# Three moves in the prologue of a hyperbolic attention kernel: the second batch's log map, head 0's query and shift rows, and the exponential's table

## The chip, the cores and the metric

The kernel runs on one core of one Trainium2 chip, as one launch. The metric is device time in microseconds (us), as the median over runs. Beside it stands one profiled execution, whose trace is read here. Engines are named as the profile names them: PE is TensorE's matmul side and PEld its weight loads, DVE is VectorE, ACT is ScalarE, POOL is GpSimd, SP is SyncE, and SPq is SyncE's own queue of DMA issues.

## The reference

The input x has 2 batches of 2048 tokens with 256 numbers each. The block is

```python
x = x + layernorm(attention(layernorm(x)))
x = x + layernorm(channel_mix(layernorm(x)))
```

and attention is hyperbolic: tokens are taken to a tangent space by a log map, projected to 16 heads of 16 dimensions, and each head's dimension 0 is recomputed from the others.

```python
def _log_map(x, y):
    y = _project(y)                       # clip to +-8, dim 0 = sqrt(1 + sum of squares + EPS)
    xy = jnp.minimum(_inner(x, y)[..., None], -(1.0 + EPS))
    d = jnp.maximum(jnp.arccosh(jnp.maximum(-xy, 1.0 + EPS)), 0.001)
    direc = y + xy * x
    dn = jnp.sqrt(jnp.maximum(_inner(direc, direc), EPS))[..., None]
    return d * direc / (dn + EPS)

v = _log_map(mu, x)
q, k = proj_h(v @ Wq.T), proj_h(v @ Wk.T)   # clip to +-5, dim 0 = sqrt(1 + sum of squares + EPS)
vv = heads(v @ Wv.T)
sc = (-q[..., :1] @ k[..., :1].T + q[..., 1:] @ k[..., 1:].T) / dh ** 0.5
out = softmax(sc) @ vv
return _project(_exp_map(mu, out @ Wo.T))
```

The channel mix has three products of 256 by 256 with a sigmoid gate and a squared ReLU.

## The kernel before

Each engine has an order of work written out by hand, and semaphores tie the orders together. Tokens are handled in 8 chunks of 512 (`CHUNKS`, 4 per batch), attention in 32 heads (`HEADS`, 16 per batch) of 2048 queries by 2048 keys.

**The prologue** has three stretches. First, x is normalised for batch 0, and a log map gives each token a factor. The log map (`log_map(b, stage)`, on VectorE from L758, on ScalarE from L479) goes back and forth between the two engines: ScalarE computes a root or logarithm of 128x16 numbers, VectorE works on with it (L775 to L781, L763 to L771), in three stages. VectorE then multiplies tokens by the factor (`to_token`, L802) and TensorE transposes them (`turn`, L1213). Second, for each of chunks 0 to 4 (`EARLY` is 5), TensorE projects the transposed tokens (`project(c, t)`, L1227; t = 0, 1 are the query's halves and 2, 3 the key's) and makes the values (`values`, L1220). VectorE clips each projection (`clip(c, t)`, L810), ScalarE squares it (`make_square`, L502) and rounds it to float16 (`part0`, L507), and GpSimd makes the remainder (`low_part`, L364). When all four squares are there, TensorE sums them over each head (`norms`, L1245), ScalarE takes the root (`make_root`, L522), VectorE scales it to dimension 0 (`scale_dim0`, L816), and ScalarE and GpSimd split it in two float16 parts (`part00`, L528; `low_part0`, L356). Between these steps the engines do the same normalising for batch 1, and in chunk 3 its log map. On ScalarE this log map stands behind chunk 3's square 0 and root of chunk 2, ahead of square 1. On VectorE it stands behind all four clips of chunk 3, and `to_token(4)` follows it.

Third, queries and keys go through DRAM. SyncE writes the parts there (`store`, L234; `store0`, L224, for dimension 0) and reads back head by head (`load_head`, L242 to L250). Head 0 is read chunk by chunk instead (`load_first(c)`, L276 to L282): it waits until all of chunk c is stored, then issues six loads of keys and, last, one of query rows. SyncE's order is: stores of chunk c, with `store0(c - 1)` behind the second of them, then `load_first(c - 1)`; after the last chunk of batch 0 `store0(3)`, `load_first(3)`, the whole of head 1, the stores of chunk 4, `store0(4)`, head 0's shift row, and head 2.

**The shift.** Before a head's scores are made, a bound on them is found for each query: VectorE adds keys in groups of four (`sum_groups`, L871 and L876), TensorE multiplies query rows with these sums (`pair_scores`, L1273), VectorE takes the maxima (`max_pair`, L881), TensorE turns them (L1280), and VectorE writes the shift row (`set_shift`, L888). Two small DMAs place it as one more row of the queries (`place_shift`, L258). The first score product of a head waits for them. For heads 1 to 31 all this lies inside the head before; for head 0 it lies bare in the prologue.

**The heads.** For each of 16 key blocks TensorE makes scores (`scores`, L1379), ScalarE takes the exponentials of 128x1024 numbers at a time (L584), and TensorE weighs the values (`weigh`, L1392). Chunks 5 to 7 are projected in pieces between them. Before its first exponential ScalarE waits for `store0(4)` to have landed, as the probabilities (`probs`) use the memory of `work`, where the dim-0 parts (`parts0`) were. ScalarE's table of functions is changed by a load that is put in automatically wherever the next function needs another table (`ACT_TABLE_LOAD` in the trace).

After the heads come the output projection, the exponential map and the channel mix; the change touches nothing in them.

## Time and profile before

| | us |
|---|---|
| median of 3 runs | 1336.19 |
| lowest and highest run | 1332.15, 1336.5 |
| profiled execution, its own time | 1336.52 |
| span of the profiled execution | 1334.7 |
| granted clock of TensorE, mean over the span | 0.971 |

```profile
span 1334.7 us, 20415 instructions
PE 1192.9 (89%) x7888; PEld 375.6 (28%) x7888; DVE 674.3 (51%) x1209; ACT 1124.5 (84%) x1345; POOL 133.7 (10%) x152
PE   0876799999999999999999999999999999868794
DVE  5675444455444544443344444343333443598987
ACT  2463799999999999999999999999999998647572
PEclk9997799999999999999999999999999999989897
```

The second of these lines gives each engine's busy time, its share of the span and the number of instructions. The four lines of digits cut the span into 40 slices of 33 us: each digit is the busy share in tenths, with 9 for nine tenths or more. In the line PEclk it is the clock that TensorE was granted, in tenths of 2.4 GHz. The prologue is the first four or five slices, the heads run to the 34th or so, and the rest is the tail. Engine times overlap, so a busy share says nothing by itself of what sets the end.

### The profile page before, as it was taken

Reading aid. Unit: us, or ns where it says so; the run is one execution under the profiler, and the core shown is the slowest. Engines: PE = TensorE matmul, PEld = TensorE weight load, DVE = VectorE, ACT = ScalarE, POOL = GpSimd, SP = SyncE. Lnnn points to the kernel's source line nnn. Section 1 sums busy time; section 2 is a strip of 40 time slices with the busy share of each in tenths; the row PEclk is TensorE's granted clock in tenths of the full one; section 3 lists DMA queues with packets and bytes.
Section 4 is the critical chain, followed back from the end, with each engine's and each line's share of the span. In section 5 each row is a group of like instructions: output and inputs, shape, how many; then the busy total and the mean of one; then the engine's idle time right before and its main releaser. Section 6 shows DMA issues by size and latency. Waiting matters only on the chain.

```text
span 1334.7 us, 20415 instructions
## 1 busy us (share of the span) xinstructions
PE 1192.9 (89%) x7888; PEld 375.6 (28%) x7888; DVE 674.3 (51%) x1209; ACT 1124.5 (84%) x1345; POOL 133.7 (10%) x152
## 2 busy tenths in 40 slices
PE   0876799999999999999999999999999999868794
PEld 0442122222222222222222222222222223346563
DVE  5675444455444544443344444343333443598987
ACT  2463799999999999999999999999999998647572
POOL 3233000001000100000000000000000011130113
PEclk9997799999999999999999999999999999989897
DMA  5123111111111111101100000000011000000003
GB/s 183 40 72 85 32 32 32 32 32 34 32 32 32 34 32 31 32 26 27 33 29 29 28 25 24 25 25 25 24 30 32 29 8 1 1 1 1 1 17 110
DMA packets 32668, 45.03 MB, mean 34 GB/s; under 512 B 5121, under 2 KB 24697, under 8 KB 32571
## 3 DMA queue, kind: packets, MB, share of 16 engines
q1 hardware_dynamic: 32571, 43.73, 11.1%
q8 instruction: 62, 1.02, 0.3%
q14 instruction: 35, 0.29, 0.1%
HBM read 31.00 MB, written 12.58 MB: 33 GB/s over the span
## 4 chain that ended last, share of the span: by engine, by line
PE 41%; ACT 24%; issue 19%; DVE 13%; POOL 1%; DMA 1%; SPq 0%; ACTq 0%; DVEq 0%; POOLq 0%
ACT work L584 22%; PE ps L1392 17%; PE ps L1379 11%; PE ps L1220 4%; PE ps L1227 3%; DVE stats L704 3%; PE ps L1295 2%; PE ps L1273 2%; DVE work L1113 1%; PE ps L1400 1%; DVE v_sb L1074 1%; DVE y_sb L1074 1%; DVE v_sb L961 1%; POOL k_three L349 1%; DVE group_max L881 1%
## 5 line engine op out<-in xcount | busy, mean ns | idle before, releaser
L584 ACT ACTIVATE work<-ps 128x1024 f32<-128x1024 f32 x1024 | 972.1, 1023 | 55.8 <-PE ps L1379 52.1
L1392 PE MATMUL ps<-work,v_head 128*32 128x512 f32 x4096 | 548.0, 607 | 0.5 <-ACT work L584 0.5
L1379 PE MATMUL ps<-q_three,k_three 64*128 64x512 f16 x2048 | 397.1, 387 | 38.8 <-ACT work L584 23.8
L881 DVE TENSOR_REDUCE group_max<-ps 128x2 f32<-128x1024 f32 x256 | 312.9, 1225 | 203.3 <-PE ps L1273 203.3
L1379 PEld LDWEIGHTS ps<-q_three,k_three 64*128 64x128 f16 x2048 | 98.1, 93 | 611.8 <-ACT work L584 506.5
L1392 PEld LDWEIGHTS ps<-work,v_head 128*32 128x32 f32 x4096 | 80.7, 108 | 130.7 <-issue 119.6
L970 DVE COPY oT<-ps 128x512 f32<-128x512 f32 x32 | 22.1, 691 | 184.1 <-PE ps L1392 184.1
L1273 PE MATMUL ps<-group_sums,q_three 48*128 48x512 f16 x512 | 99.7, 387 | 9.5 <-DMA q_three<-q_parts 6.0
L1213 PE MATMUL ps<-ident_sb,token 128*128 128x128 f32 x168 | 25.8, 304 | 58.8 <-DVE token L802 42.7
L377 POOL TENSOR_TENSOR v_head<-v_sb,one_col 128x256 f32<-128x256 f32 x32 | 19.6, 614 | 554.4 <-PE ps L1392 554.4
L888 DVE TENSOR_SCALAR shift_row<-ps 16x128 f16<-16x128 f32 x32 | 8.9, 279 | 81.2 <-PE ps L1280 81.2
L1227 PE MATMUL ps<-work,w_kf 128*128 128x512 f32 x64 | 33.3, 669 | 11.2 <-DVE work L1113 11.2
L364 POOL TENSOR_TENSOR parts<-square,parts 120x512 f16<-120x512 f32 x12 | 13.9, 1162 | 285.8 <-DVE parts L832 285.8
L1213 PEld LDWEIGHTS ps<-ident_sb,token 128*128 128x128 f32 x168 | 21.6, 156 | 64.7 <-issue 40.0
L466 ACT ACTIVATE sc_sd<-sc_var,ln_eps 128x16 f32<-128x16 f32 (+2 forms) x9 | 2.7, 303 | 39.0 <-DVE sc_var L720 37.2
L1220 PE MATMUL ps<-w_v,vT 128*128 128x256 f32 x128 | 34.1, 394 | 0.0
L502 ACT ACTIVATE square<-work 120x512 f32<-120x512 f32 x20 | 12.5, 627 | 23.7 <-DVE work L810 23.7
L364 POOL TENSOR_TENSOR parts<-work,parts 120x512 f16<-120x512 f32 x20 | 23.6, 1178 | 79.3 <-ACT parts L507 79.2
L1273 PEld LDWEIGHTS ps<-group_sums,q_three 48*128 48x128 f16 x512 | 24.7, 93 | 23.8 <-issue 11.5
L1220 PE MATMUL ps<-w_o,vT 128*128 128x256 f32 x128 | 31.1, 399 | 0.0
L1113 DVE SCALAR_TENSOR_TENSOR work<-work,mu_sb,v_sb 128x512 f32<-128x512 f32 x32 | 26.0, 875 | 8.6 <-ACT v_sb L632 8.6
L1220 PE MATMUL ps<-w_vf,square 128*128 128x256 f32 x128 | 29.0, 380 | 0.1
(166 smaller groups left out, 864.0 us busy)
## 6 DMA issues: line engine op xcount, KB each, us to landing
k_three<-k_parts SPq DMA_DIRECT2D x62, 128.0 KB
q_three<-q_parts SPq DMA_DIRECT2D x62, 128.0 KB
x_sb<-in_x SPq DMA_DIRECT2D x8, 512.0 KB, 8.7
out<-y_sb SPq DMA_DIRECT2D x8, 512.0 KB, 2.9
k_three<-k_parts SPq DMA_DIRECT2D x62, 64.0 KB
q_parts<-parts SPq DMA_DIRECT2D x16, 240.0 KB, 5.8
k_parts<-parts SPq DMA_DIRECT2D x16, 240.0 KB, 5.7
k_three<-k_parts SPq DMA_DIRECT2D x62, 60.0 KB
```

Source lines behind the costliest of these rows:

```text
L364: nc.gpsimd.tensor_tensor(parts[0:SR, t, 1, :], source[0:SR, t, :], parts[0:SR, t, 0, :], ALU.subtract).then_inc(s_p1, 1)
L584: nc.scalar.activation(probs[:, (g * KB + kb) % PROBS, :].rearrange("p (f a q) -> p f a q", f=2, a=2)[:, :, half, :], ps[:, half * 2:half ...
L704: last = nc.vector.bn_stats(stats[:, c * CB + j, :], src[:, c * CB + j, first:D])
L881: nc.vector.tensor_reduce(group_max[:, g % 2, :, pair], ps[:, bank:bank + 2, :], AX_X, ALU.max).then_inc(s_gmax, 1)
L1074: last = nc.vector.tensor_scalar(dst(j), src[:, blk, :], sc[shift][:, blk:blk + 1], sc[scale][:, blk:blk + 1], ALU.subtract, ALU.mult)
L1113: last = nc.vector.scalar_tensor_tensor(mixed[:, c % 2, w, k, :], xT[:, c % 2, k, 1:CT + 1], mu_sb[:, w, k:k + 1], mix_prev[:, c % 2, w, k ...
L1213: last = nc.tensor.transpose(ps[:, 4 + k, j * P:(j + 1) * P], token[:, par, j, k * P:(k + 1) * P], ident_sb[:, :])
L1220: last = nc.tensor.matmul(ps[:, bank, (j % 2) * D:(j % 2 + 1) * D], left[:, k, j * P:(j + 1) * P], w[:, k, :], start=(k == 0), stop=(k == ...
L1227: last = nc.tensor.matmul(ps[0:rows, bank, :], w[:, k, dt * rows:(dt + 1) * rows], right[:, k, :], start=(k == 0), stop=(k == KT - 1))
L1273: last = nc.tensor.matmul(ps[:, bank + half, :], qT[g % 3][row:row + GROUP_ROWS, pair * P:(pair + 1) * P], group_sums[row:row + GROUP_ROWS ...
L1379: last = nc.tensor.matmul(ps[:, half * 2 + n, :], kT[g % 3][rows, kb * P:(kb + 1) * P], qT[g % 3][rows, half * CT:(half + 1) * CT], start= ...
L1392: last = nc.tensor.matmul(ps[c * VW:(c + 1) * VW, 6 + g % 2, :], v_head[:, g % 2, kb, :], probs[:, (g * KB + kb) % PROBS, c * CT:(c + 1) * ...
```

## The change

On VectorE, batch 1's log map and the tokens of chunk 4 come ahead of clips 2 and 3 of chunk 3 (that is, between its second and its third clip) instead of behind them. Head 0's query rows are no longer loaded by SyncE in `load_first` but by ScalarE, one DMA for each of the four chunks (`load_queries`): chunk 0's rows in chunk 2's round, chunk 1's in chunk 3's, chunk 2's in chunk 4's, each behind `part00`, and chunk 3's after the rounds. `load_first` waits for the key stores alone now, and `load_queries` for those of the queries. Head 0's shift row is placed by ScalarE too (`place_first_shift`); SyncE waits until it has landed before it loads head 2. And behind the last `part00` ScalarE takes one exponential of a column of zeros into a column of its own that is never read (`first_exp`), and so loads the exponential's table there.

```diff
--- before.py
+++ after.py
@@ -82,6 +82,7 @@
         eps_col = sb("eps_col", [P, 1])
         one_col = sb("one_col", [P, 1])
         zero_col = sb("zero_col", [P, KT])
+        first_exp = sb("first_exp", [P, 1])
 
 
         x_sb = sb("x_sb", [P, BLOCKS, D])
@@ -266,7 +267,7 @@
 
             def load_first(c):
 
-                for t in range(4):
+                for t in (2, 3):
                     sp.wait_ge(s_store[t], 16 * (c + 1))
                 sp.wait_ge(s_store0[c % 2], 64 * (c // 2 + 1))
                 cols = slice(c * CT, (c + 1) * CT)
@@ -277,10 +278,6 @@
                                  high.unsqueeze(0).broadcast_to([2, DH, CT])).then_inc(s_k[0], 16)
                     sp.dma_start(kT[0][row + 2 * DH:row + 3 * DH, cols], low).then_inc(s_k[0], 16)
                     sp.dma_start(kT[0][row + 3 * DH:row + SHIFT_ROW, cols], low[0:DH - 1, :]).then_inc(s_k[0], 16)
-                row = c // 2 * HALF
-                queries = q_parts[0, :, :, 0, cols].rearrange("s i t -> (s i) t")
-                sp.dma_start(qT[0][row:row + HALF, c % 2 * CT:(c % 2 + 1) * CT],
-                             queries.unsqueeze(0).broadcast_to([2, 2 * DH, CT])).then_inc(s_q[0], 16)
 
             for c in range(BC):
                 for t in range(4):
@@ -297,7 +294,7 @@
             for t in range(4):
                 store(BC, t)
             store0(BC)
-            place_shift(0, 0)
+            sp.wait_ge(s_shift, 32)
             load_head(0, 2, 2)
 
             def stored_late(g):
@@ -526,6 +523,24 @@
                 act.wait_ge(s_dim0, c + 1)
                 after(act, s_store0[c % 2], 64 * (c // 2))
                 nc.scalar.activation(parts0[:, c % 2, 0, :], dim0[:, c % 2, :], ACT.Copy).then_inc(s_z0, 1)
+
+            def load_queries(c):
+
+                for t in range(2):
+                    act.wait_ge(s_store[t], 16 * (c + 1))
+                act.wait_ge(s_store0[c % 2], 64 * (c // 2 + 1))
+                row = c // 2 * HALF
+                queries = q_parts[0, :, :, 0, c * CT:(c + 1) * CT].rearrange("s i t -> (s i) t")
+                act.dma_start(qT[0][row:row + HALF, c % 2 * CT:(c % 2 + 1) * CT],
+                              queries.unsqueeze(0).broadcast_to([2, 2 * DH, CT])).then_inc(s_q[0], 16)
+
+            def place_first_shift():
+
+                act.wait_ge(s_shrow, 1)
+                for half in range(2):
+                    row = half * HALF + SHIFT_ROW
+                    act.dma_start(qT[0][row:row + 1, :],
+                                  shift_row[half * PAIRS:(half + 1) * PAIRS, :]).then_inc(s_shift, 16)
 
             def turned(c):
                 act.wait_ge(s_tr, c + 1)
@@ -553,6 +568,8 @@
                 v_copy(c, 0)
                 if c > 0:
                     part00(c - 1)
+                if c > 1:
+                    load_queries(c - 2)
                 make_square(c, 2)
                 part0(c, 2)
                 if c == 1:
@@ -566,8 +583,11 @@
                     norm_sd(BC + 1)
                 if c == 2:
                     norm_squares(BC + 2)
+            load_queries(BC - 1)
             make_root(EARLY - 1)
             part00(EARLY - 1)
+            nc.scalar.activation(first_exp[:, :], zero_col[:, 0:1], ACT.Exp)
+            place_first_shift()
 
             def exp_map(b):
                 answer("u", "ss", ACT.Sqrt, b, eps_col, own=(e_ss, KB) if b == 1 else None)
@@ -904,15 +924,12 @@
                 if c > 0:
                     scale_dim0(c - 1)
                 if c == BC - 1:
-                    clip(c, 2)
-                    clip(c, 3)
                     for stage in range(3):
                         log_map(1, stage)
                     to_token(c + 1)
                 norm_step(c, 0)
-                if c != BC - 1:
-                    clip(c, 2)
-                    clip(c, 3)
+                clip(c, 2)
+                clip(c, 3)
                 norm_step(c, 1)
                 norm_step(c, 2)
                 norm_step(c, 3)
```

## Rows read from the trace of the kernel before

**Rows 1.** The heads: busy us (instructions) by engine, granted clock, DMA share.
```profile
150.00:1150.00 1000.00, 972.65 (x6955) 241.32 (x6948) 434.85 (x568) 950.65 (x1003) 60.06 (x81) 1.00 0.09 27
```

**Rows 2.** ScalarE's timeline, 76 to 125 us: start, duration, instruction, idle before.
```profile
90.09 0.31 ACT L466 ACTIVATE sc_y<-sc_ss,one_eps 128x16 f32<-128x16 f32 x1
...
97.56 0.61 ACT L502 ACTIVATE square<-work 120x512 f32<-120x512 f32 x1
...
101.00 0.64 ACT L502 ACTIVATE square<-work 120x512 f32<-120x512 f32 x1
...
117.24 0.63 ACT L507 ACTIVATE parts<-work 120x512 f16<-120x512 f32 x1
```

**Rows 3.** VectorE's timeline of the same stretch.
```profile
94.58 0.17 DVE L775 TENSOR_SCALAR sc_z<-sc_y 128x16 f32<-128x16 f32 x1
...
97.97 4.42 DVE L802 TENSOR_SCALAR token<-y_sb,sc_f 128x256 f32<-128x256 f32 x8
...
122.32 0.43 DVE L876 TENSOR_TENSOR group_sums<-unread 112x512 f16<-112x512 f16 x1
```

**Rows 4.** TensorE's timeline, in the prologue and in the tail.
```profile
82.35 1.07 PE L1245 MATMUL ps<-square,headsum_sb 120*32 120x256 f32 x16 [0.57 <-ACT square L502]
...
99.17 1.97 PE L1213 MATMUL ps<-ident_sb,token 128*128 128x128 f32 x8 [5.23 <-DVE token L802]
101.70 1.94 PE L1245 MATMUL ps<-square,headsum_sb 120*32 120x256 f32 x16 [0.56 <-ACT square L502]
...
124.47 1.03 PE L1273 MATMUL ps<-group_sums,q_three 48*128 48x512 f16 x4 [5.99 <-DMA q_three<-q_parts]
...
1232.48 1.09 PE L1213 MATMUL ps<-ident_sb,token 128*128 128x128 f32 x8 [2.66 <-DVE token L1074]
...
1304.60 5.40 PE L1227 MATMUL ps<-work,w_kf 128*128 128x512 f32 x8 [2.38 <-DVE work L1113]
```

**Rows 5.** Two windows, as in rows 1, read for the clock (PEclk).
```profile
96.00:98.00 2.00, 0.00 (x0) 0.00 (x0) 0.68 (x5) 1.97 (x4) 0.00 (x0) 0.84 0.00 0
...
1305.00:1307.00 2.00, 2.00 (x4) 0.74 (x3) 2.00 (x3) 0.00 (x0) 0.00 (x0) 0.67 0.75 254
```

**Rows 6.** The chain of waits in the prologue: start us, duration us, what.
```profile
83.42 3.62 PE ps L1227 x8
...
103.64 3.71 PE ps L1227 x4
...
120.14 4.24 DMA q_three<-q_parts
...
135.79 3.82 DMA q_three<-shift_row
...
140.35 1.28 ACT L584
...
141.65 1.95 ACT work L584 x2
```

**Rows 7.** DMA issues of SyncE's queue, 113 to 180 us.
```profile
120.14 0.52 SPq L282 DMA_DIRECT2D q_three<-q_parts  x1
120.70 0.58 SPq L242 DMA_DIRECT2D k_three<-k_parts  x1
...
125.02 3.34 SPq L234 DMA_DIRECT2D q_parts<-parts  x2
...
135.04 1.40 SPq L258 DMA_DIRECT2D q_three<-shift_row  x2
...
165.81 1.38 SPq L258 DMA_DIRECT2D q_three<-shift_row  x2
```

**Rows 8.** Windows as in rows 1, for DMA share and GB/s.
```profile
137.50:138.00 0.50, 0.00 (x0) 0.00 (x0) 0.00 (x0) 0.00 (x0) 0.00 (x0) 0.50 0.13 47
138.00:138.50 0.50, 0.00 (x0) 0.00 (x0) 0.00 (x0) 0.00 (x0) 0.00 (x0) 0.50 0.96 125
...
168.50:169.00 0.50, 0.50 (x10) 0.03 (x2) 0.00 (x0) 0.50 (x1) 0.00 (x0) 1.00 0.00 0
```

## The prediction, made before the changed kernel was run

> **What bounds the kernel now.** I read the page's slices first: after the first four or five of forty, TensorE and ScalarE stand at nine tenths or more for some 1000 us, the 32 heads. The row of that stretch shows it: TensorE is busy 972.65 us of 1000, ScalarE 950.65 [rows 1]. Nothing in the diff touches that loop, so the change can pay only by letting head 0 start earlier. The first score product starts at 139.66 us (the shift row's transfer in the chain, 135.79 + 3.82 = 139.61, and then the matmul). The rest of the kernel is behind that start, in a fixed order on engines without slack, so a microsecond won before it is one of the whole time. So I then read the chain of waits up to 146 us, and beside it the timelines of ScalarE, VectorE, TensorE and SyncE from 76 us on.
>
> The reader is to see five places. (1) The log map of batch 1: ScalarE has its first root at 90.09 + 0.31 = 90.40, but VectorE takes it up only at 94.58, as it waits for clips 2 and 3 of chunk 3 first; ScalarE, whose queue has the log map ahead of square 1, resumes squares at 97.56 [rows 2, 3]. (2) TensorE meanwhile stands 5.23 us, from 93.94, waiting for tokens. Its granted clock drops from 2.4 to 1.2 GHz inside 96 to 98 us, and the projection at 103.64 still runs slowly [rows 4 to 6]. (3) Head 0's last query rows are issued on SyncE's queue behind six key loads, and land at 124.38; the group sums had been ready at 122.32 + 0.43 = 122.75 [rows 3, 6]. (4) The shift row takes 4.57 us from its issue at 135.04 to 139.61 [rows 6, 7]. (5) The exponential's table is loaded only when the first scores are there, 1.28 us [rows 6].
>
> **Part A: the log map moved up on VectorE.** Nothing is added. VectorE has finished the dim-0 scaling ahead of it by 89.5, so the log map starts when its root arrives, 90.43 instead of 94.58: 4.15 us earlier. Its own length stays 3.36 us (94.58 to the end of the factor's last instruction, just ahead of the token row at 97.97). Tokens of chunk 4 then start at 93.82; four of the eight instructions there let TensorE go at 99.17 before, 1.20 us after their start, so they are ready at about 95.0 [rows 3, 4]. Clips 2 and 3 come behind them, at 95.0 and 95.6, and are done by 96.3, each 0.69. ScalarE's square 1 starts at 97.56 - 4.15 = 93.41. Square 3 was 3.44 us behind it (101.00) [rows 2]. One of the new query issues stands between, and I take for it the 0.52 us that this form costs on SyncE [rows 7]. Square 2 can thus start at about 95.8, when clip 2 is ready. Square 3 starts at 101.00 - 4.15 + 0.52 = 97.37, and the norm product that waits for it at 98.07 instead of 101.70: **3.63 us** from this.
>
> The cost of an issue on ScalarE has no row. From below it is nothing (the engine could go on while the descriptors are made), from above the 1.67 us of half of the store pair at 125.02, 3.34 us for two [rows 7]. I take 0.52, the same form's at 120.14; it is on the path once, in chunk 3. In chunk 2 ScalarE waits 0.33 us for a clip right behind it, and the 0.2 us left over are hidden, as batch 1's root is set by a VectorE clamp of its own; in chunk 4 a wait of 1.57 us for the values covers it; after the loop it stands in 0.67 us of waiting for the norms.
>
> **The clock.** TensorE would now stand 1.0 us (93.94 to 95.0), turn tokens for 1.04, and stand about 2.0 more. Before the idle 5.23 us ended, it had lost its clock. If it keeps it, the norm product takes 1.07 us as in chunk 2 instead of 1.94, and chunk 4's first projection 1.81 (half of 3.62) instead of 3.71 [rows 4, 6]: 0.87 + 1.90 = **2.8 us**. Late in the trace one gap of 2.66 us left the clock high and one of 2.38 was followed by a fall inside 1305 to 1307 [rows 4, 5], so this is a term with two ends, 0 and 2.8; I take 2.8, since neither new gap is as long as either of them, and keep 0 as a rival. Clip 0 of chunk 4, which followed that projection at 107.37, comes at about 101.0; every step from there to the store of chunk 3's dim 0 hangs on this clip and was run at 2.4 GHz, so it keeps its distance. Parts A and clock: 6.4 us.
>
> **Part B: query rows on ScalarE's queue.** Chunk 3's rows go out when ScalarE is through with chunk 4, which was 117.24 + 0.63 = 117.87 and becomes 111.5, instead of 120.14. The transfer took 4.24 us [rows 6], and even so would be there by 115.7; on its way it can compete with the key loads (96 KB against 64), which I bound by 0 to 0.5 us on the keys. The group sums become last: 122.75 - 6.4 = 116.35. TensorE was at 124.47 [rows 4], 0.1 after the landing, so it starts at 116.45: 8.0 us earlier, of which **1.6** are this part's. Pair products and maxima keep their length (VectorE's reductions, 1.14 us each, bound them, not the clock). The shift row is issued at 127.0.
>
> **Part C: the shift row on ScalarE's queue.** On SyncE it stood behind the loads of head 1 and the stores of chunk 4. Right up to 138.0 the DMA share is 0.13 at 47 GB/s, two of sixteen engines at work (0.13 x 16 = 2.1) on what is left of these, and at 138.0 it jumps to 0.96 [rows 8]. So I read most of the 4.57 us as standing in that queue. The next head's shift row, issued at 165.81 when the engines were idle, is over by 168.50 at the latest (from there the engines' share is zero) [rows 7, 8]: 2.7 us. On a queue of its own, with two engines still busy for the other one, I take 3.0 us; the ends are 2.3 and 4.57. Gain **1.6** (0 to 2.3). The scores would start at 139.66 - 6.4 - 1.6 - 1.6 = 130.06.
>
> The Trainium skill (DMA: Bandwidth & Descriptors, Issuing engines are not separate DMA queues) says that all issuing engines share the same sixteen DMA engines and that spreading saves only the sequencer's time. By that rule this part gives nothing, which is the second rival.
>
> **Part D: the table load.** It goes behind the last dim-0 copy, at about 117, where ScalarE has 10 us of nothing. The load began at 140.35 and the first exponential at 141.65 [rows 6]: **1.3 us** off the path, so the first exponential could start at 130.06 + 0.69 = 130.75.
>
> The Trainium skill (ScalarE: Activation LUTs, What ACT_TABLE_LOAD costs) adds a drain of 1.38 us to the 1.28 of a load. By it the term would be 2.66; here load and exponential are 0.02 us apart, so the trace does not agree.
>
> **What is late next.** ScalarE's first exponential also waits for the dim-0 store of chunk 4, because the probabilities reuse that memory. Its pieces are issued on SyncE between the stores that start at 125.02 and the shift row at 135.04, behind head 1's loads, and by the same reading land only when the two busy engines are through, near 138.1; before, this was hidden by the shift row. SyncE's load of head 1 starts 6.4 + 0.56 = 7.0 us earlier (120.70 before, one issue less ahead of it) [rows 7], so that point comes to 131.1. It is later than 130.75, and the first exponential starts at about 131.2: 141.65 - 131.2 = **10.4 us** earlier. The loads of head 2, which now wait for the shift row, start near 130 instead of 136.49; VectorE wants them after the next shift row, past 155.
>
> **Sum.** The profiled execution took 1336.52 us for a span of 1334.7. 1336.5 - 10.4 = 1326.1. It is 0.3 us from the median of the three runs (1336.19), so I give 1326.0.
>
> **Rivals.**
> Low clock in chunk 3: TensorE's two short gaps together still drop the clock, the fall after 2.38 us speaks for it, the 2.66 us gap against. 2.8 us go, the rest stays: 1328.8.
> Same sixteen engines: the shift row is slowed by head 1's traffic on any queue and takes its 4.57 us from issue; the plateau until 138.0 speaks for traffic, but only on two engines. Scores at 131.6, first exponential at 132.3: gain 9.3, 1327.2.
> Late store: the dim-0 store of chunk 4 lands where the shift row did relative to SyncE's queue, 139.6 - 7.0 = 132.6. Gain 9.0, 1327.5.
> No effect of the early table: a second load appears in front of the first exponential, 130.06 + 0.69 + 1.30 = 132.05 instead of 131.2: 0.85 us go, 1327.0. Against it, nothing stands between the two that uses another table.
> Half: another wait holds chunk 4 (SyncE's issue of its stores, 3.34 us for a pair, say), and of the 6.4 us two thirds or all are lost: gains of 6.1 to 4.0, 1330.4 to 1332.5. Against it, the steps between clip 0 of chunk 4 and the dim-0 store followed each other within 0.1 to 0.5 us.
> Slower: ScalarE does not run on behind a transfer but is held until it has landed. With 4.24 us for each query issue, chunks 2 and 3 lose 3.7 each, chunk 4 4.24 - 0.52 - 1.57 = 2.1, and the second piece of the shift row waits for the first, 4: 13.6 us against 10.4, 1339.7; with the page's 5.8 us of the large stores for each, 1344. It decides from about 5 us for one issue. Nothing like it shows on SyncE, where the same form takes 0.52 [rows 7].
>
> **How the numbers follow.** Forecast 50%, low clock 20, same engines 10, late store 7, table 3, half 7, slower 3. The lower end allows for a shift row in 2.3 us together with a store that isn't late (gain 11.6, 1325) and for some 4 us that the shown runs differ by among themselves (1332.15 to 1336.5): 1321.5. The upper end takes in low clock with late store (1336.5 - 9.0 + 2.8 = 1330.3) and the better part of half: 1331. Change of up to 0.3%, 4 us, is what measurement can't tell from none, so faster means below 1332.2: all cases but the worst of half (and an unlucky draw of the clock) and slower. Faster 0.90, same 0.07, slower 0.03.
>
> **What would show it.** In the profile after: the log map's first VectorE instruction at 90.4; the norm product of chunk 3 at 98 in 1.07 us, clock 1.00 from 96 to 112; the group sums and not the query rows releasing the first pair product, near 116.4; the shift row landing 3 us after its issue; no table load beside the first exponential; that exponential released by a DMA near 131, not by TensorE; the 1000 us of heads as long as before. I am wrong if the issues on ScalarE take above 1 us each, if the chain at 100 to 116 runs through SyncE's queue, or if the stretch behind the first exponential is longer than before by what the start has won.

## The result, and the profile after

| | before | changed |
|---|---|---|
| median of 5 runs, us | 1336.19 | 1325.49 |
| lowest and highest | 1331.19, 1336.5 | 1324.74, 1326.96 |
| profiled execution, its span | 1334.7 | 1323.7 |
| TensorE's granted clock, mean | 0.971 | 0.977 |

The ratio is 0.9933, with a 95% interval of 0.9912 to 0.9954, so the changed kernel is faster, clear of the noise. The medians are 10.7 us apart, and 1326.0 was forecast. The interval is wide because the runs of the kernel before fall in two groups, near 1332 and near 1336 us. That turned out to belong to the case, as the experiments show.

Here is the changed kernel, stretch by stretch. ScalarE's and VectorE's timelines around the log map (start, duration, instruction; lines of code after the change):

```profile
89.49 0.31 ACT L463 ACTIVATE sc_y<-sc_ss,one_eps 128x16 f32<-128x16 f32 x1
92.83 0.61 ACT L499 ACTIVATE square<-work 120x512 f32<-120x512 f32 x1
92.88 0.52 ACTq L534 DMA_DIRECT2D q_three<-q_parts  x1
...
96.59 0.63 ACT L499 ACTIVATE square<-work 120x512 f32<-120x512 f32 x1
...
109.84 0.51 ACTq L534 DMA_DIRECT2D q_three<-q_parts  x1
...
89.83 0.18 DVE L795 TENSOR_SCALAR sc_z<-sc_y 128x16 f32<-128x16 f32 x1 [0.94 <-ACT sc_y L463]
93.23 1.14 DVE L822 TENSOR_SCALAR token<-y_sb,sc_f 128x256 f32<-128x256 f32 x4
94.29 1.28 DVE L830 TENSOR_SCALAR work<-ps 120x512 f32<-120x512 f32 x2
```

They answer to [rows 2, 3]: VectorE takes up the root as it comes, the four token instructions that chunk 4 waits for go first, and the two clips follow. ScalarE's queue of DMA issues (ACTq) makes its issue while the square of the same moment runs (92.88 beside 92.83), so an issue did not occupy the engine. TensorE's timeline:

```profile
94.43 1.09 PE L1230 MATMUL ps<-ident_sb,token 128*128 128x128 f32 x8 [1.08 <-DVE token L822]
97.27 1.07 PE L1262 MATMUL ps<-square,headsum_sb 120*32 120x256 f32 x16 [1.75 <-ACT square L499]
98.27 3.69 PE L1244 MATMUL ps<-vT,w_q 128*120 128x512 f32 x8
...
116.73 1.04 PE L1290 MATMUL ps<-group_sums,q_three 48*128 48x512 f16 x4 [5.54 <-DVE group_sums L896]
130.99 1.04 PE L1396 MATMUL ps<-q_three,k_three 64*128 64x512 f16 x4 [4.03 <-DMA q_three<-shift_row]
```

Two windows (busy time by engine, then granted clock, DMA share, GB/s):

```profile
96.00:98.00 2.00, 0.73 (x16) 0.42 (x16) 1.86 (x4) 2.00 (x5) 1.24 (x2) 1.00 0.51 139
136.00:138.00 2.00, 2.00 (x18) 0.44 (x14) 0.82 (x1) 1.25 (x2) 0.00 (x0) 0.71 0.13 53
```

The norm product takes 1.07 us where it took 1.94 [rows 4], the clock is at 1.00 where it fell [rows 5], and the first pair product is released by the group sums and no longer by the query rows. The chain of waits (start, duration, what):

```profile
108.22 1.52 DMA k_parts<-work
...
112.80 2.55 DMA k_three<-k_parts
...
128.07 2.88 DMA q_three<-shift_row
```

ScalarE's timeline at the start of head 0:

```profile
117.38 1.28 ACT L589 ACT_TABLE_LOAD   x1
118.67 0.20 ACT L589 ACTIVATE first_exp<-zero_col 128x1 f32<-128x1 f32 x1
127.31 1.41 ACTq L542 DMA_DIRECT2D q_three<-shift_row  x2
131.71 1.02 ACT L604 ACTIVATE work<-ps 128x1024 f32<-128x1024 f32 x1 [12.83 <-PE ps L1396]
```

The table is loaded 14 us ahead of its use, and the first exponential follows the scores after 0.72 us. It is TensorE that releases it, not the dim-0 store.

The 11.0 us between the two spans can be laid out by landmarks, all from these rows and [rows 2, 4, 6, 7]:

| stretch | before | changed | difference |
|---|---|---|---|
| start to the log map's first root | 90.09 | 89.49 | -0.60 |
| to the first pair product | 34.38 | 27.24 | -7.14 |
| to the shift row's issue | 10.57 | 10.58 | 0.0 |
| to the first scores | 4.62 | 3.68 | -0.94 |
| to the first exponential | 1.99 | 0.72 | -1.27 |
| to the end of the span | 1193.05 | 1191.99 | -1.06 |

So 9.35 us are in places that were forecast, and 1.66 in two that weren't: the first and the last stretch.

### The profile page after: what moved, and what is told of

Same layout as the page of the kernel before. It is cut to its first block, busy times and chain, and to the rows that moved or that the text cites. A ratio compares the mean times of both kernels' runs of the same rounds, so it can differ in the third digit from the quotient of the medians.

```text
span 1323.7 us, 20416 instructions
## 1 busy us (share of the span) xinstructions
PE 1189.8 (90%) x7888; PEld 374.6 (28%) x7888; DVE 673.2 (51%) x1209; ACT 1124.7 (85%) x1346; POOL 133.7 (10%) x152
## 4 chain that ended last, share of the span: by engine, by line
PE 40%; ACT 25%; issue 20%; DVE 13%; POOL 1%; DMA 1%; ACTq 0%; SPq 0%; DVEq 0%; POOLq 0%
ACT work L604 22%; PE ps L1409 17%; PE ps L1396 11%; PE ps L1237 3%; DVE stats L724 3%; PE ps L1312 2%; PE ps L1244 2%; PE ps L1290 2%; DVE work L1130 1%; PE ps L1417 1%; DVE v_sb L1091 1%; DVE y_sb L1091 1%; DVE y_sb L768 1%; DVE v_sb L978 1%; POOL k_three L346 1%
```

## The experiments

Each is timed in rounds beside the kernel before, and distances are counted from the log map's first root where the start of the program differs. Lines of code shift by a few from kernel to kernel.

**1. The log map alone.**

```diff
                 if c == BC - 1:
-                    clip(c, 2)
-                    clip(c, 3)
                     for stage in range(3):
                         log_map(1, stage)
                     to_token(c + 1)
                 norm_step(c, 0)
-                if c != BC - 1:
-                    clip(c, 2)
-                    clip(c, 3)
+                clip(c, 2)
+                clip(c, 3)
```

> Only batch 1's log map moved ahead of clips 2 and 3 of chunk 3. Theory: square 3 of chunk 3 comes some 4 us earlier and TensorE keeps 2.4 GHz through the norm product (1.07 us) and the first projection of chunk 4 (1.9 us), so clip 0 of chunk 4 is 6.5 us earlier against the log map's first root, and so are head 0's first scores: about 6.5 us less than before, 1329 to 1330. Rival (order alone): the clock is what it was, the norm product takes 1.94 and the projection 3.71, and 3.7 us are gained. Rival (held elsewhere): chunk 4 hangs on the stores' issue and gains 2 us or less.

Measured: 1329.54 (1327.78 to 1332.3, 10 runs) beside 1335.61, ratio 0.9974 with 0.9961 to 0.9988. TensorE's timeline:

```profile
96.75 1.07 PE L1242 MATMUL ps<-square,headsum_sb 120*32 120x256 f32 x16 [1.75 <-ACT square L502]
...
116.21 1.04 PE L1270 MATMUL ps<-group_sums,q_three 48*128 48x512 f16 x4 [5.54 <-DMA q_three<-q_parts]
```

Two pieces of its chain of waits:

```profile
112.46 3.65 DMA q_three<-q_parts
127.54 4.84 DMA q_three<-shift_row
```

With its root at 88.97, the norm product is 7.78 us behind it, exactly as in the changed kernel and 3.83 less than before (101.70 - 90.09 = 11.61). The first pair product is 27.24 behind it, again exactly as in the changed kernel. So this part alone makes the whole 7.14 us against this profile of before. (0.65 us of it come behind clip 0 of chunk 4, where the query rows took 3.65 us from issue to landing and not 4.24.) Its median shows 6.1, about what the first working had for it, 6.4. In this profile a part is given back in the second piece of the chain: the shift row lands 5.59 us after its issue at 126.79, a microsecond later than before. The other runs have no profile that would show the same.

**2. The query rows alone** (with `load_queries` as in the change).

```diff
 load_first(c):
-                for t in range(4):
+                for t in (2, 3):
                     sp.wait_ge(s_store[t], 16 * (c + 1))
...
-                sp.dma_start(qT[0][row:row + HALF, c % 2 * CT:(c % 2 + 1) * CT],
-                             queries.unsqueeze(0).broadcast_to([2, 2 * DH, CT])).then_inc(s_q[0], 16)
...
+                if c > 1:
+                    load_queries(c - 2)
...
+            load_queries(BC - 1)
```

> Only head 0's query rows moved to ScalarE's queue. Theory (the queues compete): the group sums release the first pair product, but the key loads land about 0.9 us later than with the queries behind them, as in the changed kernel, so the first pair product is 0.7 to 0.8 us earlier and the time 0.7 us less. Rival (no competition): the keys land as before and 1.6 us are gained. Rival: the issues on ScalarE hold its squares by 0.5 us each, and nothing is gained.

Measured: 1334.37 (1331.41 to 1336.52, 10 runs) beside 1335.61, ratio 0.9996 with 0.9982 to 1.0011: nothing that can be told from none. SyncE's issues, VectorE and TensorE:

```profile
116.81 0.62 SPq L276 DMA_DIRECT2D k_three<-k_parts  x1
117.47 0.69 SPq L278 DMA_DIRECT2D k_three<-k_parts  x1
...
123.40 0.42 DVE L885 TENSOR_TENSOR group_sums<-unread 112x512 f16<-112x512 f16 x1
123.97 1.04 PE L1282 MATMUL ps<-group_sums,q_three 48*128 48x512 f16 x4 [5.70 <-DVE group_sums L885]
```

From the first key issue to the end of the group sums it is 7.0 us (123.82 - 116.81), where it was 5.83 (122.75 - 116.92) and in experiment 1 6.06 (115.34 - 109.28). The changed kernel has 6.76. Over all profiles with unsplit loads it is 5.8 to 6.1 us with the query rows on SyncE's queue and 6.6 to 7.0 with them on ScalarE's. So the query rows on the other queue cost the keys 0.5 to 1.2 us, and of the 1.6 us between query rows and group sums a quarter is left here (0.37 us: 34.01 from root to first pair product, the root being at 89.96, instead of 34.38).

**3. The shift row alone.**

```diff
-            place_shift(0, 0)
+            sp.wait_ge(s_shift, 32)
...
             part00(EARLY - 1)
+            place_first_shift()
```

> Only head 0's shift row moved to ScalarE's queue; SyncE waits for it before it loads head 2. Theory (a queue of its own passes the loads that wait on SyncE's): the row lands 3.6 us after its issue instead of 4.6, with the engines' plateau of 0.13 still on, and 0.9 us are gained. Rival (same sixteen engines, same wait): 4.6 us and no gain, and the landing stays about 1.5 us behind the end of the plateau.

Measured: 1335.53 (1331.91 to 1336.72, 10 runs), ratio 1.0006 with 0.9992 to 1.002. The row was issued at 131.75 and landed at 133.00 + 3.26 = 136.26, 4.51 us later: the rival's figure of 4.6, not 3.6. This profile happens to be of a run of the faster group (1332.01); its timeline of TensorE shows what sets the groups apart:

```profile
100.72 1.79 PE L1254 MATMUL ps<-square,headsum_sb 120*32 120x256 f32 x16 [0.56 <-ACT square L502]
102.44 3.69 PE L1236 MATMUL ps<-vT,w_q 128*120 128x512 f32 x8
```

TensorE loses its clock in chunk 3's gap here as well, but has it back for the two projections: 3.69 us against the 5.7 of the profiled run of before.

**4. The table alone.**

```diff
             part00(EARLY - 1)
+            nc.scalar.activation(first_exp[:, :], zero_col[:, 0:1], ACT.Exp)
```

> Only the first exponential's table loaded in the prologue. Theory: the load of 1.28 us leaves the path, the first exponential starts 0.7 us after the scores instead of 2.0, and 1.3 us are gained. Rival (low clock): TensorE is still at 1.2 GHz and the stretch behind is its own, so that the start is won and half of it or more is given back within the first blocks of head 0.

Measured: 1332.92 (1330.8 to 1333.83, 10 runs), ratio 0.9988 with 0.9977 to 0.9999. The load sits at 123.66, and the first exponential starts at 139.33, 0.71 us behind the scores at 138.62, instead of 1.99. TensorE was still at 1.2 GHz there (granted clock 0.50 until 144.9). The start is won in full. Behind it the span goes on for 1192.2 us (1331.5 - 139.33), less than the 1193.05 of before, so nothing was given back in this run. The 2.7 us of the medians are more than the 1.3 of the mechanism; with two groups on the other side a median can't say that closely.

**5. The kernel before, with TensorE kept busy in the gap.**

```diff
+            def warm(n, cols=CT):
+                for _ in range(n):
+                    nc.tensor.matmul(ps[0:SR, 3, 0:cols], w_sb["k"][:, 0, 0:SR], vT[:, 0, 0, 0:cols],
+                                     start=True, stop=True)
...
+                    if c == BC - 1:
+                        warm(5)
                     turn(c + 1)
```

> The kernel before, with five extra products of TensorE into an unused bank between chunk 3's last projection and chunk 4's transposes (their results are read by nothing). Theory (the clock is a term by itself): with the log map where it was, TensorE keeps 2.4 GHz through the gap, the norm product takes 1.07 instead of 1.94 us and chunk 4's first projection 1.9 instead of 3.7, clip 0 of chunk 4 is 2.8 us earlier against the log map's first root, and the runs no longer fall in two groups near 1332 and 1336 but lie near 1333. Rival (order alone): the log map's order made the whole gain and the time stays at 1335 to 1336.

Measured: 1332.23 (1331.13 to 1333.07, 10 runs) beside 1335.35 (1331.31 to 1336.86, 16 runs), ratio 0.9983 with 0.9972 to 0.9994. TensorE's timeline:

```profile
92.97 4.46 PE L1234 MATMUL ps<-vT,w_k 128*120 128x512 f32 x10
98.36 1.09 PE L1213 MATMUL ps<-ident_sb,token 128*128 128x128 f32 x8 [0.94 <-DVE token L802]
100.89 1.07 PE L1250 MATMUL ps<-square,headsum_sb 120*32 120x256 f32 x16 [1.44 <-ACT square L502]
101.89 3.69 PE L1227 MATMUL ps<-vT,w_q 128*120 128x512 f32 x8
```

With the log map where it was, useless work takes 3.1 us off the median and leaves one group, at the place of the faster runs. Clip 0 of chunk 4 comes 14.64 us behind the root here, 17.28 in the profile of before and 15.35 in that of experiment 3. So the clock is a term by itself, of the size forecast, but only against the slower runs: 2.64 us against them, and 0.7 against the faster one (a norm product of 1.07 us instead of 1.79). The groups fit this. In the profiled runs of before (1336.52) and of experiment 2 (1336.27) TensorE had its clock back only when chunk 4's first projection was over, inside 106 to 108 us, and in the faster run of experiment 3 (1332.01) ahead of it, inside 102 to 104. These are three profiles; that every run of a group is of its kind is not shown. The transposes lost clock as well (1.97 us instead of 1.09), but nothing waited for that: the norm product is released by square 3, 0.56 us after they are done.

**6. The changed kernel, with the shift row back on SyncE's queue.**

```diff
-            sp.wait_ge(s_shift, 32)
+            place_shift(0, 0)
...
-            place_first_shift()
```

> The changed kernel with head 0's shift row back on SyncE's queue. Theory (the row waits for head 1's loads on the two DMA engines that they use, and its own queue passes only part of them): it lands 19 us after head 1's first load issue instead of 17.7, about 5 us after its own issue, and the time is 1 to 1.7 us more than the changed kernel's 1325.5. Rival (a queue makes no difference): 3.6 us after its issue and 1325.5.

Measured: 1325.3 (1324.98 to 1329.76, 6 runs), ratio 0.9944 with 0.9925 to 0.9963. SyncE's issue and TensorE's first scores:

```profile
126.94 1.41 SPq L259 DMA_DIRECT2D q_three<-shift_row  x2
130.53 1.04 PE L1395 MATMUL ps<-q_three,k_three 64*128 64x512 f16 x4 [3.93 <-DMA q_three<-shift_row]
```

Two windows at the end of the loads of head 1:

```profile
128.00:129.00 1.00, 0.00 (x0) 0.00 (x0) 0.04 (x1) 0.00 (x0) 0.00 (x0) 0.50 0.15 51
129.00:130.00 1.00, 0.00 (x0) 0.00 (x0) 0.00 (x0) 0.00 (x0) 0.00 (x0) 0.50 0.11 19
```

It lands 3.54 us after its issue, as soon as on ScalarE's queue (3.64). The theory that I had predicted with falls: between these two profiles the queue that issues the row makes no difference. In both the share stands near 0.13 to 0.15 until the loads of head 1 are through (129.3 here, 129.8 in the changed kernel, read in windows of 0.1 us), and the row is there 1.2 and 1.1 us later.

**7. The changed kernel, with each load that writes one source twice split in two.**

```diff
-                    sp.dma_start(kT[buf][row:row + 2 * DH, :],
-                                 high.unsqueeze(0).broadcast_to([2, DH, T])).then_inc(s_k[buf], 16)
+                    for copy in range(2):
+                        sp.dma_start(kT[buf][row + copy * DH:row + (copy + 1) * DH, :], high).then_inc(s_k[buf], 16)
```

and the same for the query rows, for head 0's chunks and in the counts that are waited for.

> The changed kernel with each load that writes one source twice (a broadcast over a leading dimension of 2) split in two plain loads, for keys and queries, of head 0's chunks and of every head. Theory (two engines carried these loads): the plateau of 0.13 is gone, head 1 is loaded some 8 us sooner, and the shift row lands 2.2 to 2.7 us after its issue instead of 3.6: 1 to 1.4 us less than the changed kernel; head 0's key loads have two issues more, 0.8 us later in issue, and land sooner behind it, between no change and 0.8 us worse. In all 1324 to 1325.5. Rival (the latency is the small transfer's own): the shift row still takes 3.6 us, and the time is 1325.5 to 1326.5. Rival (issues on SyncE bound the heads): above 1330.

Measured: 1324.91 (1324.57 to 1326.94, 4 runs), ratio 0.9936 with 0.9911 to 0.996. ScalarE's issue and TensorE's first scores:

```profile
126.40 1.91 ACTq L544 DMA_DIRECT2D q_three<-shift_row  x2
129.41 1.04 PE L1398 MATMUL ps<-q_three,k_three 64*128 64x512 f16 x4 [3.36 <-DMA q_three<-shift_row]
```

Two windows ahead of it:

```profile
124.00:125.00 1.00, 0.02 (x2) 0.00 (x0) 1.00 (x2) 0.00 (x0) 0.00 (x0) 0.50 0.00 0
127.00:128.00 1.00, 0.00 (x0) 0.00 (x0) 0.46 (x2) 0.00 (x0) 0.00 (x0) 0.50 0.01 2
```

The plateau is gone: all of head 1 and chunk 4's stores are through before 124, and the shift row lands 2.96 us after its issue (its second piece starts at 127.67 and takes 1.69), in spite of an issue that took 1.91. The key loads recover too: from the first issue to the end of the group sums it is 5.98 us (115.67 - 109.69) against 6.76. The first scores come 40.04 us behind the root, against 41.50. The median shows only 0.6 us of these 1.5, which is no more than the changed kernel's own runs differ by; experiment 8 shows where this profile gave the rest back.

**8. The changed kernel, with TensorE kept busy from chunk 4's norm product to the first scores.**

```diff
             pe.wait_ge(s_vcopy, 2 * EARLY)
+            warm(5)
             for pair in range(PAIRS):
                 pair_scores(0, pair, 4 + 2 * (pair % 2))
+                warm(1, CH)
             turn_max(0, 4)
+            warm(3)
+            warm(1, CH)
```

> The changed kernel with extra products of TensorE into an unused bank while it waits for the group sums, behind each pair product and while it waits for the shift row (read by nothing). Theory (the low clock costs time in head 0's first blocks): TensorE meets the first scores at 2.4 GHz, ScalarE no longer waits 1.3 us for it behind the fourth exponential, and 2 to 3 us are gained, 1323 or less. Rival (the exponentials bound head 0 in any case): 1325.5. Rival (the extra products delay the real ones): above 1326.

Measured: 1326.36 (1323.94 to 1329.06, 5 runs), ratio 0.9945 with 0.9926 to 0.9965; the profiled run took 1323.94. In its timeline ScalarE makes its first twenty exponentials without a break:

```profile
131.06 18.95 ACT L604 ACTIVATE work<-ps 128x1024 f32<-128x1024 f32 x20 [12.89 <-PE ps L1405]
```

But the first scores do not wait for the shift row here. They follow the last of the extra products:

```profile
125.76 4.87 PE L1251 MATMUL ps<-vT,w_k 128*120 128x512 f32 x8
130.20 0.63 SPq L243 DMA_DIRECT2D k_three<-k_parts  x1
130.56 0.61 PE L1405 MATMUL ps<-q_three,k_three 64*128 64x512 f16 x4
```

SyncE waits for the row before it loads head 2, so by 130.20 the row was there; the extra products, most of them at 1.2 GHz, cost the scores about 0.3 us. The rival that they delay the real ones is right by that much.

What head 0's first blocks at 1.2 GHz cost can be read over all fourteen profiles, from the time at which the clock is back (from its window: 136 to 138 at 0.71 means 137.16 in the changed kernel) and the time from the first exponential to the end of the span:

| kernel | first exponential | clock back after | exponential to end |
|---|---|---|---|
| before | 141.65 | 6.9 | 1193.05 |
| 2 | 141.20 | 7.1 | 1193.2 |
| changed, once more (11) | 131.98 | 7.5 | 1193.4 |
| 7 | 130.12 | 6.8 | 1193.0 |
| 5 | 137.76 | 5.8 | 1192.4 |
| 4 | 139.33 | 5.6 | 1192.2 |
| changed | 131.71 | 5.5 | 1192.0 |
| 1 | 134.41 | 5.1 | 1192.1 |
| 6 | 131.24 | 5.2 | 1192.0 |
| 3 | 138.30 | 4.9 | 1191.9 |
| 9 | 132.38 | 4.5 | 1191.3 |
| 10 | 131.32 | 4.5 | 1191.4 |
| 8 | 131.06 | 0, never low there | 1191.0 |
| 12 | 129.62 | 0, never low there | 1190.6 |

The longer the clock is away, the longer the rest, by 2.8 us from end to end, and the two profiles of one and the same changed kernel (5.5 and 7.5 us, 1192.0 and 1193.4) differ by this as others do. So the last line of the landmarks, -1.06 us, goes with the clock, by luck of the execution; and experiment 7 had bad luck with it. The theory's 2 to 3 us for this term were too many: against the two profiles of the changed kernel this one gives 1.0 and 2.4. The median, 1326.36, does not show even that. The expectation of 1323 or less was missed by every run (the fastest took 1323.94).

**9. The changed kernel, with the query rows back on SyncE's queue** (experiment 2's diff backwards: `load_first` as before, no `load_queries`).

> The changed kernel with head 0's query rows back on SyncE's queue (log map, shift row and table as changed). Theory (the query rows stand ahead of head 1's loads on their two engines): the shift row lands 5 to 5.6 us after its issue, as with the log map alone, instead of 3.6; the first pair product keeps its distance of 27.2 us from the log map's first root, as the sooner group sums make good what the query rows cost; 1.5 to 2 us more than the changed kernel, 1327. Rival (the query rows' queue bought nothing at all): the shift row lands after 3.6 us, 1325.5. Rival (my first working): the first pair product is 1.6 us later as well, 1328.5 or more.

Measured: 1327.09 (1325.53 to 1329.9, 4 runs), ratio 0.9945 with 0.9927 to 0.9964. The first pair product is 27.52 us behind the root (116.90 - 89.38), released by the query rows, and 27.24 and 27.49 in the two profiles of the changed kernel (experiment 11 is the second). The shift row lands 4.15 us after its issue (127.47 to 131.62), not 5 to 5.6. This speaks against the theory that the query rows ahead of head 1's loads hold up the shift row; the median agrees with it and is no proof, since the same kernel as changed gave 1327.24 in this set of runs.

**10. The changed kernel, with TensorE kept busy in chunk 3's two gaps** (`warm` reads chunk 3's `vT` here).

```diff
+                    if c == BC - 1:
+                        warm(1, CT, 1)
                     turn(c + 1)
+                    if c == BC - 1:
+                        warm(1, CT, 1)
+                        warm(1, CH, 1)
```

> The changed kernel with one extra product of TensorE in the short gap ahead of chunk 4's transposes and one and a half in the gap behind them, into an unused bank (read by nothing). Theory (the two gaps together sometimes drop the clock, which makes the slower runs near 1329): no run above 1328, median 1325 to 1325.5. Rival (the slower runs have another source): some runs stay near 1329.

Measured: 1326.31 (1324.46 to 1326.56, 5 runs), ratio 0.9935 with 0.992 to 0.995. No run lies above 1328, as the theory had it, but the median is 0.8 us above its range. What five runs without one near 1329 are worth is taken up in the next experiment.

**11. The changed kernel once more**, with no edit.

> The changed kernel as it is, once more, for its spread beside the others. Theory (its two short gaps sometimes drop the clock): some of its runs lie 3 to 4 us above the rest, near 1329, and the median stays at 1325 to 1326. Rival (no such drop): all lie within 1324.5 to 1327, as the first five did.

Measured: 1327.24, ratio 0.9945 with 0.9928 to 0.9961. The six runs are 1324.79, 1325.78, 1327.21, 1327.27, 1329.36 and 1329.37. Two of six lie more than 4 us above the fastest, as two of six did in experiment 6 (1328.96, 1329.76; there 4 to 5), one of five in experiment 8 and one of four in experiment 9. None did among the first five runs of the changed kernel and the four of experiment 7, which makes six of 30; with the gaps filled, in experiments 10 and 12, none of nine does. That is what a clock lost in the gaps in some executions would look like. But at six in 30, nine runs without one come up by chance about once in eight times. No profile fell in such a run, and in all profiles of the new order the norm product takes 1.07 us, so this is a pattern of times and is not shown by a trace. In this profile the shift row took 4.2 us:

```profile
126.99 1.41 ACTq L542 DMA_DIRECT2D q_three<-shift_row  x2
131.26 1.03 PE L1396 MATMUL ps<-q_three,k_three 64*128 64x512 f16 x4 [4.62 <-DMA q_three<-shift_row]
```

**12. All of it: the changed kernel with the diffs of experiments 7, 8 and 10.**

> The changed kernel with the split loads, the extra products in chunk 3's two gaps and those from the group sums to head 0's first scores, all together. Theory (the gains add): shift row 3.0 us after its issue as with the split loads, no blocks of head 0 at 1.2 GHz (0.9 to 1.5 us), no drop in the gaps: 1322.5 to 1324, in one group. Rival (the extra products delay the pair products or the first scores by as much): 1325 to 1326.

Measured: 1322.11 (1321.39 to 1322.81, 4 runs) beside 1335.62, ratio 0.9906 with 0.9887 to 0.9926: the best of all, and in one group. ScalarE and TensorE at the start of head 0:

```profile
126.11 1.91 ACTq L544 DMA_DIRECT2D q_three<-shift_row  x2
129.62 18.96 ACT L606 ACTIVATE work<-ps 128x1024 f32<-128x1024 f32 x20 [11.62 <-PE ps L1412]
...
129.12 0.61 PE L1412 MATMUL ps<-q_three,k_three 64*128 64x512 f16 x4 [0.35 <-DMA q_three<-shift_row]
```

The window ahead of it, with the clock as the third number from the end:

```profile
120.00:130.00 10.00, 7.76 (x29) 2.94 (x27) 6.80 (x9) 0.38 (x1) 0.00 (x0) 1.00 0.33 101
```

The clock is at 1.00, the shift row lands 2.96 us after its issue as in 7, the extra products end before it does, and from the first exponential the span has 1190.6 us left. Against the changed kernel's 11 runs (median 1325.81) it is 3.7 us less. The spans are 3.5 us apart: 1.75 from root to first scores, 0.2 more to the first exponential, 1.4 behind it and 0.1 ahead of the root.

## Why the prediction was right, and where it was wrong

**The log map (3.63 us forecast).** 3.83, by root and norm product. The 4.15 us that it starts earlier and its own length were right. The 0.52 us for the issue on ScalarE were wrong: it costs nothing, since experiment 1, which has no such issue, has the same 7.78 us. Chunk 2's issue (at 76.83) took 1.11 us, above the 1 us that the prediction named as a sign of being wrong, and it held nothing up either: the norm product of that chunk waits 0.57 us for its square, as before. What took 0.3 of the 4.15 is between squares 1 and 3 (92.83 and 96.59, 3.76 us apart instead of 3.44), and 0.20 of it is the wait for clip 2, which comes behind the tokens (square 2 at 95.01).

**The clock (2.8).** 2.65 in the profiles: from the norm product to clip 0 of chunk 4 it was 5.67 us and is 3.02. Experiment 5 shows it without the log map. Only the picture of one clock loss was too simple: the kernel before has profiles with the long loss and one with a shorter loss, against which the term is 0.7, and some runs of the changed kernel may lose the clock too.

**The query rows (1.6).** Between nothing and 0.7. This step failed. The group sums did become last, and the query rows were no longer late; but the key loads lost 0.5 to 1.2 us to them, where 0 to 0.5 was the bound. From clip 0 of chunk 4 to the first pair product it is 17.10 us before and 16.44 in the changed kernel, but the profile of before is the worst of its kind: over six profiles with the rows on SyncE's queue it is 16.45 to 17.10, over the six unsplit ones with them on ScalarE's 16.24 to 16.73. The means are 0.25 us apart, less than either spread. The term was bounded by bytes, 64 KB beside 96 (the profile's list of DMA issues has 126 KB for the six key loads: 32, 16 and 15, twice). What counts is which engines carry them: both kinds of load write one source twice, and experiment 7, which splits them, gives the keys their time back. The first pair product came 8.0 us earlier by forecast and 7.7 in the trace: 6.48 by the log map and its clock, 0.66 here, and 0.60 in the first stretch.

**The shift row (1.6).** 0.94 in the profile, and none of it shown to come from the queue. This step failed in its mechanism. The reading of the plateau [rows 8] was right: the row waits for the loads of head 1 on two engines, and with them spread it lands after 2.96 us, just what I had taken. The conclusion that a queue of its own passes them was wrong. Over the profiles with the unsplit loads it took 3.5 to 5.6 us on SyncE's queue (before, 1, 2, 4, 5, 6) and 3.6 to 4.5 on ScalarE's (changed, 3, 9, 10, 11). What they share is the end of the plateau, read in windows of 0.1 us: on ScalarE's queue the row lands 1.1 us behind it in all five, and on SyncE's 1.2 to 2.5 us behind it (138.2 and 139.61 before, 129.9 and 132.38 in experiment 1). On SyncE's queue head 2's loads are issued right behind the row, while in the changed kernel they wait until it has landed. Whether they cost the row these up to 1.4 us is not shown. The second rival, the same sixteen engines, had the mechanism, though its 4.57 us were too many: the plateau ended 2.5 us after the row's issue in the changed kernel and 3.2 before.

The Trainium skill (DMA: Bandwidth & Descriptors, Issuing engines are not separate DMA queues) says what this rival rests on, that DMAs of all issuing engines run on the same sixteen and interleave there. The traces agree, with 3.64 us on ScalarE's queue beside 3.54 on SyncE's in experiment 6. Of the two engines the same page of the Trainium skill says, in Why a DMA increments its semaphore by 16 and not by 1, that a DMA is spread over the largest number up to 16 that divides the slowest dimension of both sides; for a broadcast of 2 that is 2. The share of 0.13, 2.1 of 16, and its absence in experiment 7 agree.

**The table (1.3).** 1.27, and 1.28 in experiment 4. No drain beside the load can be seen: at 117.38 the load follows the copy before it within 0.02 us, and the exponential at 118.67 follows the load within 0.01.

**The dim-0 store as next in line (0.45 us lost).** It didn't happen: TensorE released the first exponential. The loads of head 1 were through at about 130, a microsecond before the forecast 131.1.

**What made the sum come out.** Forecast gain 10.4, spans 11.0 apart, medians 10.7. The query rows fell short by 0.9 us and the shift row by 0.7. Against these 1.6 stand the 0.45 us of a loss that did not come, 0.1 in the terms of log map and clock together (6.48 for 6.4), and 1.66 us that the sum did not have. Of these last, 0.6 are in the first projection of chunk 0, where TensorE's clock comes back at another moment in each execution (6.38 us for eight instructions in the profile before, 5.80 in the changed kernel's, 5.25 in that of experiment 11, the same kernel), and 1.06 are the same in head 0. Both are luck of the profile, and so in good part is the sum that came out. The fairer account is: about 6.5 us by the log map's order, 2.65 of them the clock (4.5 and 0.7 against the faster runs of before), 1.3 by the table, and nothing beyond some tenths that can be told by the two moves to ScalarE's queue.

## What to carry to other kernels

Two moves of DMAs to another queue bought little here, as the same DMA engines carried the transfers beside them; where transfers stand in line, count the engines that carry them (share times 16), and try to split a transfer whose leading dimension is small. Put ahead of a long wait on an in-order engine what another engine waits for, and count what TensorE's clock does in the gap as a term with two ends. When runs of a kernel fall in groups, find the place in the trace first, since a single profile carries one group's luck, here some 4 us.

## What the hardware showed beyond the expected

- A DMA issue on ScalarE's queue did not hold up the engine's activations: issues of 0.50 to 0.52 us ran beside squares (92.88 beside 92.83), and three of the four started before the copy that stands ahead of them in the program (76.83 before 78.77, 92.88 before 94.40, 104.51 before 105.42).
- A small transfer (2 KB a piece) waited for large ones of another queue as for those of its own: it landed 3.54 us after its issue on SyncE's, 3.64 on ScalarE's, 2.96 once the large ones were spread.
- Useless products bought time: 3.1 us of median for 4.5 us of work in the kernel before, though nothing against its faster runs (1332.23 beside 1332.1). Between group sums and first scores they also cost some, about 0.3 us in experiment 8.
